# Split float32r projections in a cross attention stage, and combine weights brought by DMA in a mixture-of-experts stage

**Trace summary.** How to read it: one execution, slowest core, us unless ns; L and a number is a source line. 1 busy time by engine, 2 the same in 40 slices (tenths; PEclk the granted TensorE clock), 3 DMA queues, 4 the chain that set the end, 5 groups by cost and what they waited for, 6 DMA issues and landing times. The chain is left out here.

```text
span 1802.0 us, 35746 instructions
## 1 busy us (share of the span) xinstructions
PE 1599.3 (89%) x11762; PEld 1106.1 (61%) x11788; DVE 1364.8 (76%) x3356; ACT 1167.1 (65%) x2997; POOL 1032.5 (57%) x1380
## 2 busy tenths in 40 slices
PE   5999997599999778659999999999999999998565
PEld 3666665377777557625666666666666666666332
DVE  3777774667676658759988988988988988886685
ACT  3777774354545367447777777777777777764485
POOL 2444544156556547576666666666666666650287
PEclk9999999799999979979999999999999999999655
DMA  7200000000000000000000000000000000000000
GB/s 202 67 2 2 2 2 2 1 1 1 1 1 1 1 1 1 1 0 1 1 2 1 1 1 1 1 1 1 1 1 1 1 1 2 1 2 1 4 23 23
DMA packets 25896, 16.42 MB, mean 9 GB/s; under 512 B 4617, under 2 KB 25073, under 8 KB 25586
## 3 DMA queue, kind: packets, MB, share of 16 engines
q1 hardware_dynamic: 25714, 14.14, 2.9%
HBM read 12.04 MB, written 2.10 MB: 8 GB/s over the span
## 5 line engine op out<-in xcount | busy, mean ns | idle before, releaser
L1437 ACT ACTIVATE e_prob<-psum,e_neg_max 128x256 f32<-128x256 f32 x512 | 235.5, 471 | 193.5 <-DVE e_neg_max L1322 131.4
L1270 POOL TENSOR_TENSOR e_rs<-e_ssm,minus_half 128x8 f32<-128x8 f32 x192 | 339.9, 1770 | 16.0
L1322 DVE TENSOR_REDUCE e_neg_max<-psum 128x2 f32<-128x512 f32 x256 | 163.0, 679 | 74.9 <-PE psum L1515 74.9
L796 POOL TENSOR_TENSOR c_hid_part<-wg,c_hid_part 128x512 fp32r<-128x512 f32 x112 | 144.8, 1296 | 118.3 <-ACT c_hid_part L853 117.8
L1268 POOL TENSOR_SCALAR e_ssm<-e_ss 128x8 f32<-128x8 f32 x192 | 58.1, 303 | 253.3 <-DVE e_ss L1342 253.2
L1556 PEld LDWEIGHTS psum<-ident,e_qk 128*128 128x128 f32 x768 | 93.3, 141 | 128.2 <-issue 120.9
L1532 PE MATMUL psum<-ident,e_prob 128*128 128x128 f32 x1024 | 161.9, 281 | 7.9 <-DVE e_probT L1328 7.7
L371 ACT ACTIVATE a_prob<-psum,a_neg_max 128x128 f32<-128x128 f32 x512 | 139.2, 389 | 19.3 <-DVE a_neg_max L307 19.3
L1336 DVE TENSOR_SCALAR e_prob<-e_prob,e_rden 128x256 f32<-128x256 f32 x512 | 147.0, 351 | 4.5
L1515 PE MATMUL psum<-e_kT,e_qT 64*128 64x256 f32 x1024 | 145.9, 404 | 0.0
L1532 PEld LDWEIGHTS psum<-ident,e_prob 128*128 128x128 f32 x1024 | 112.7, 141 | 53.3 <-issue 53.0
(11 more groups left out here) (277 smaller groups left out, 3916.9 us busy)
## 6 DMA issues: line engine op xcount, KB each, us to landing
ctx_tok<-in_ctx SPq DMA_DIRECT2D x4, 512.0 KB, 8.0
out_dram<-f_xo SPq DMA_DIRECT2D x32, 64.0 KB, 1.5
x_tok<-in_x SPq DMA_DIRECT2D x4, 448.0 KB, 6.6
wkv<-in_L_xattn_Wkv SPq DMA_DIRECT2D x1, 1024.0 KB, 7.5
expert_of<-in_c_expert_of SPq DMA_DIRECT2D x1, 704.0 KB, 6.6
wg<-in_L_ffn_w_gate SPq DMA_DIRECT2D x1, 704.0 KB, 4.5
wu<-in_L_ffn_w_up SPq DMA_DIRECT2D x1, 704.0 KB, 5.7
wd<-in_L_ffn_w_down SPq DMA_DIRECT2D x1, 704.0 KB, 6.7
```

The lines of the kernel that those rows point to most:

```text
L796: nc.gpsimd.tensor_tensor(hidp[1][:, n % PARTS], hid[:, n % RING], hidp[0][:, n % PARTS].bitcast(F32), ALU.subtract).then_inc(hl_s, 1)
L1270: nc.gpsimd.tensor_tensor(rs[:, c], ssm[:, c], K.half[:, 0:8], ALU.pow).then_inc(rs_s, 1)
L1322: nc.vector.tensor_reduce(neg_max[:, b4, h0:h0 + 3:2], score[odd][:].rearrange("q (h k) -> q h k", h=2), AX, ALU.max, negate=True).then_in ...
L1437: last = nc.scalar.activation(prob[:, b4, h], score[odd][:, 256 * n:256 * n + 256], ACT.Exp, bias=neg_max[:, b4, h:h + 1], accum_out=den[: ...
```

**Starting point.**

| | before |
|---|---|
| median of three runs | 1800.4 us (1797.7 to 1800.56) |
| profiled execution: time, span | 1804.15 us, 1802.0 us |
| busy over the span: PE, DVE, ACT, POOL | 89%, 76%, 65%, 57% |
| DMA after the first two of 40 slices | at most 23 GB/s |
| gate activations of `experts` (L861), first and last start | 360.8 us, 615.7 us (112 chunks) |
| q projections of `cross_attention` (L1544, wq), first and last start | 772.8 us, 1588.9 us (32 elements) |
| DVE on the combine weights' three bf16 parts (L733 to L737), start to last start | 352.46 us, 354.03 us |
| transposes of the combine weights (L755), 32 in all | 3.59 us |
| a load of ctx, 512 KB, from issue to landing | 8.0 us |
| a load of wkv, 1024 KB, from issue to landing | 7.5 us |
| ACT copy and DVE product of 128x512 float32 | 0.61 us, 0.69 us |
| granted PE clock, whole span | 0.941 |

**Task.**

```python
# experts of layer 0; combine[t, e] is nonzero for the two best experts of token t
g = silu(einsum('td,edf->etf', x, w_gate)) * einsum('td,edf->etf', x, w_up)
y = einsum('te,etd->td', combine, einsum('etf,efd->etd', g, w_down))
return y + (silu(x @ sw_gate) * (x @ sw_up)) @ sw_down
...
# cross attention of layer 1: queries from x, keys and values from ctx and x
xn, ln = layernorm(ctx), layernorm(x)
q  = ln @ Wq                                     # [128, 1024]
kv = concat([xn @ Wkv, ln @ Wkv], axis=1)        # [256, 2048]
qn, kn = rmsnorm(q) * scale, rmsnorm(k)          # per head
attn = softmax(mask(qn @ kn.T))
return (attn @ v) @ Wout + bout
```

**Change tried.** In `cross_attention` the weights Wq and Wkv and the normalised, transposed inputs are split into a float32r part and a float32r remainder. The weights are split once, at the stage's start, by ACT and DVE; the inputs once per element, by POOL (which no longer makes the copy nT2). Each projection becomes three float32r matmuls. The ring of q and k chunks has 8 places of 512 instead of 12, two buffers lie in the place of the raw weights, and the mask row is picked out of a [32, 128] tile by a column of the identity.

In `route` the combine weights are no longer split in three bf16 parts: they are transposed in float32, copied to SBUF and written to DRAM, and the stage waits for the last of these writes. In `experts` SyncE reads them back, one row broadcast over the partitions of each expert's piece of a chunk (one or two pieces, 256 KB a chunk), into a ring of four tiles; VectorE reads that tile where it read PSUM, and the product L911 is gone. The down products stand four chunks behind instead of three, with rings of six parts instead of five.

```diff
 route:
-            then(nc.vector.tensor_copy(parts[:, :, 0:NE], comb[:]))
-            then(nc.vector.tensor_tensor(rest[:], comb[:], parts[:, :, 0:NE], ALU.subtract))
-            then(nc.vector.tensor_copy(parts[:, :, NE:2 * NE], rest[:]))
-            then(nc.vector.tensor_tensor(rest[:], rest[:], parts[:, :, NE:2 * NE], ALU.subtract))
-            nc.vector.tensor_copy(parts[:, :, 2 * NE:], rest[:]).then_inc(parts_s, 1)
...
+            for i in range(NG):
+                sp.wait_ge(rows_s[i % 2], i // 2 + 1)
+                sp.dma_start(K.comb_rows[:, 512 * i:512 * i + 512], rows[:, 512 * i:512 * i + 512]
+                             ).then_inc(K.comb_out, 16)
+            sp.wait_ge(K.comb_out, 16 * NG)
 experts:
-        RING, PARTS, BACK = 3, 5, 3
+        RING, PARTS, BACK = 3, 6, 4
...
+            for n in range(NG * NEC):
+                wait(sp, h_s, n - (WIDE - 1))
+                for k, lo, hi in pieces(n % NEC):
+                    sp.dma_start(wide[lo:hi, n % WIDE, :],
+                                 K.comb_rows[k, 512 * (n // NEC):512 * (n // NEC) + 512].partition_broadcast(hi - lo)
+                                 ).then_inc(wide_s[n % WIDE], 16)
...
-                            wait(dve, c_p, t * NEC + (j + 1))
-                            nc.vector.tensor_tensor(hid[:, n % RING], up[:, b], c_ps[b][:], ALU.mult).then_inc(h_s, 1)
+                            m = t * NEC + j
+                            wait(dve, wide_s[m % WIDE], arrivals[m])
+                            nc.vector.tensor_tensor(hid[:, n % RING], up[:, b], wide[:, m % WIDE], ALU.mult
+                                                    ).then_inc(h_s, 1)
...
-                        if j < NEC:
-                            wait(pe, h_s, t * NEC + max(j - 1, 0))
-                            nc.tensor.matmul(c_ps[b][:], K.expert_ofb[:, c:c + 128], K.combT[:, bass.ds(t * 512, 512)],
-                                             start=True, stop=True).then_inc(c_p, 1)
 cross_attention:
+                        nc.gpsimd.tensor_copy(nTp[0][:, i % 4], nT[:, b]).then_inc(nTh_s, 1)
+                        wait(pool, nTh_s, i + 1)
+                        nc.gpsimd.tensor_tensor(nTp[1][:, i % 4], nT[:, b], nTp[0][:, i % 4].bitcast(F32), ALU.subtract
+                                                ).then_inc(nTp_s, 1)
...
+                for k, (m, n) in enumerate(((0, 0), (0, 1), (1, 0))):
+                    last = nc.tensor.matmul(dst, nTp[m][:, i % 4, src], w_p[n][:, c0:c0 + 512],
+                                            start=(k == 0), stop=(k == 2))
...
-                        nc.tensor.matmul(proj[c % 2][:], nT[:, b2, src], w[:, c0:c0 + 512], start=True, stop=True
-                                         ).then_inc(qk_p, 1)
+                        product(proj[c % 2][:], i2, src, c0).then_inc(qk_p, 1)
...
-                            nc.tensor.matmul(proj[n % 2][:], nT2[:, b4, src], K.wkv1[:, c0:c0 + 512],
-                                             start=True, stop=True).then_inc(v_p, 1)
+                            product(proj[n % 2][:], i4, src, c0).then_inc(v_p, 1)
```

More of the change, by code:

```diff
@@ L79, in load_later @@
     load(K.route_in, K.order[:], A["c_order"].partition_broadcast(128))
-    load(K.route_in, K.expert_of[:], A["c_expert_of"])
     for b in range(0, NB, 8):
@@ L109, in load_later @@
                  A["L1_xattn_" + w].rearrange("(p o) -> p o", o=1))
-    load(K.wx1_in, K.wq1[:], A["L1_xattn_Wq"])
-    load(K.wx1_in, K.wkv1[:], A["L1_xattn_Wkv"])
+    load(K.wx1_in, K.w_raw[:, 0:INNER], A["L1_xattn_Wq"])
+    load(K.wx1_in, K.w_raw[:, INNER:3 * INNER], A["L1_xattn_Wkv"])
     load(K.wx1_in, K.wout[:], A["L1_xattn_Wout"].rearrange("(c p) d -> p c d", p=128))
@@ L139, in load_stage @@
     K.qg = sb("qg_scaled", [128, 1])
[L140 to L141 removed]
+    K.w_raw = sb("w_raw", [D, 3 * INNER])
     K.wout = sb("wout", [128, INNER // 128, D])
@@ L683, in route @@
         comb = sb("comb", [S, NB, NE])
[L684 to L687, removed]
+        rows = sb("rows", [NE, NB * S])
+        dv, shift_s, ex, comb_s, cT_p = sem("dve"), sem("shifted"), sem("exp"), sem("comb"), sem("cT_ps")
+        rows_s = [sem(f"rows{n}") for n in range(2)]
         block = ctx.enter_context(nc.Block())
@@ L694, in copy, with _ @@
         def copy(i, engine_copy):
-            engine_copy(K.combT[0:3 * NE, 512 * i:512 * i + 512], bank[i][0:3 * NE, 0:512])
+            engine_copy(rows[:, 512 * i:512 * i + 512], K.bank[i][0:NE]).then_inc(rows_s[i % 2], 1)
+        @block.sync
+        def _(sp):
+            for i in range(NG):
[3 more added lines that the diff above has]
+            sp.wait_ge(K.comb_out, 16 * NG)
         @block.vector
@@ L730, in _ @@
             then(nc.vector.reciprocal(inverse[:], total[:]))
-            then(nc.vector.scalar_tensor_tensor(out=comb[:], in0=comb[:], scalar=2.5, in1=over(inverse[:]),
-                                                op0=ALU.mult, op1=ALU.mult))
-            then(nc.vector.tensor_copy(parts[:, :, 0:NE], comb[:]))
-            then(nc.vector.tensor_tensor(rest[:], comb[:], parts[:, :, 0:NE], ALU.subtract))
-            then(nc.vector.tensor_copy(parts[:, :, NE:2 * NE], rest[:]))
-            then(nc.vector.tensor_tensor(rest[:], rest[:], parts[:, :, NE:2 * NE], ALU.subtract))
-            nc.vector.tensor_copy(parts[:, :, 2 * NE:], rest[:]).then_inc(parts_s, 1)
+            nc.vector.scalar_tensor_tensor(out=comb[:], in0=comb[:], scalar=2.5, in1=over(inverse[:]),
+                                           op0=ALU.mult, op1=ALU.mult).then_inc(comb_s, 1)
             for i in range(0, NG, 2):
@@ L751, in _ @@
         def _(pe):
-            pe.wait_ge(parts_s, 1)
+            pe.wait_ge(comb_s, 1)
             for i in range(NG):
                 for n in range(4):
-                    last = nc.tensor.transpose(bank[i][0:3 * NE, 128 * n:128 * n + 128], parts[:, 4 * i + n, :],
-                                               K.identb[:])
+                    last = nc.tensor.transpose(K.bank[i][0:NE, 128 * n:128 * n + 128], comb[:, 4 * i + n, :],
+                                               K.ident[:])
                 last.then_inc(cT_p, 1)
@@ L781, in experts @@
         rstd = sb("rstd", [S, 4])
-        g_ps, u_ps, c_ps, yT_ps, y_ps = K.bank[0:2], K.bank[2:4], K.bank[4:6], K.bank[6], K.bank[7]
-        g_p, u_p, c_p = sem("gate_ps"), sem("up_ps"), sem("comb_ps")
+        WIDE = 4
+        wide = sb("wide", [128, WIDE, 512])
+        g_ps, u_ps, yT_ps, y_ps = K.bank[0:2], K.bank[2:4], K.bank[6], K.bank[7]
+        g_p, u_p, wide_s = sem("gate_ps"), sem("up_ps"), [sem(f"wide{n}") for n in range(WIDE)]
         g_s, u_s, h_s, d_p = sem("gate"), sem("up"), sem("hid"), sem("down_ps")
@@ L787, in experts, with pieces, _ @@
         block = ctx.enter_context(nc.Block())
+        def pieces(j):
+            c = 128 * j
+            cuts = sorted({c, c + 128} | {FE * k for k in range(NE) if c < FE * k < c + 128})
+            return [(lo // FE, lo - c, hi - c) for lo, hi in zip(cuts, cuts[1:])]
+        arrivals = [0] * (NG * NEC)
+        for n in range(NG * NEC):
+            arrivals[n] = (arrivals[n - WIDE] if n >= WIDE else 0) + 16 * len(pieces(n % NEC))
+        @block.sync
+        def _(sp):
+            for n in range(NG * NEC):
+                wait(sp, h_s, n - (WIDE - 1))
[3 more added lines that the diff above has]
+                                 ).then_inc(wide_s[n % WIDE], 16)
         @block.gpsimd
@@ L821, in body @@
                             wait(dve, u_s, n + 1)
-                            wait(dve, c_p, t * NEC + (j + 1))
-                            nc.vector.tensor_tensor(hid[:, n % RING], up[:, b], c_ps[b][:], ALU.mult).then_inc(h_s, 1)
+                            m = t * NEC + j
+                            wait(dve, wide_s[m % WIDE], arrivals[m])
+                            nc.vector.tensor_tensor(hid[:, n % RING], up[:, b], wide[:, m % WIDE], ALU.mult
+                                                    ).then_inc(h_s, 1)
                         else:
                             nc.vector.tensor_tensor(hid[:, n % RING], u_ps[b][:], gate[:, b], ALU.mult).then_inc(u_s, 1)
-                    if j == 4 and live(t - 1, NG):
+                    if j == 5 and live(t - 1, NG):
                         i = t - 1
@@ L836, in body @@
                             nc.vector.bn_aggr(mv[:, n], bn[:, n]).then_inc(agg, 1)
-                    if j == 5 and live(t - 1, NG):
+                    if j == 6 and live(t - 1, NG):
                         i = t - 1
@@ L861, in body @@
                         nc.scalar.activation(gate[:, j % 2], g_ps[j % 2][:], ACT.Silu).then_inc(g_s, 1)
+                    n = t * NJ + j - 1
+                    if live(n, NG * NJ) and t < NG + (j == 0):
+                        first(n)
                     if j == 3 and live(t - 1, NG):
@@ L1180, in cross_attention @@
     NC = 6
```

(63 more changed lines are left out.)

42 lines of the change are left out of this document (16 added, 26 removed).

**After the run.** Run time went down by 1.4%.

The changed kernel takes 1775.33 us (median of four runs, 1774.14 to 1775.88) against 1800.48 us before: a ratio of 0.9862, 95% interval 0.9845 to 0.9879, so 25 us off where 68 were forecast, and outside the forecast range.

The account below looks back on a forecast made before the run. TensorE was taken to bind both the experts and the cross attention, until VectorE binds. 1800.4 - 50 (cross attention) - 25 (experts) + 7 (fixed costs) gave about 1732 us, 8 times in 10 between 1708 and 1758.

Parts of the forecast that it names:

- 50 us off the cross attention: Cross attention: cheaper projections were to save 58 us over 32 elements, taken as 50 us.
- the new period of 24.5 us: Cross attention: an element falls from 26.3 to 24.5 us, above VectorE's 23.2 us busy; VectorE then 95% busy.
- The figures for the period: Cross attention: an element takes 26.3 us (816.1 us over 31 steps), with VectorE busy 88%, or 23.2 us.
- VectorE's order as tied to TensorE's: Cross attention: VectorE would be 95% busy and its order tied to TensorE's, so 50 us was taken instead of 58.
- The price of a projection: Cross attention: a float32 projection takes 0.86 us, a float32r triple 0.68; ten projections an element save 1.8 us.
- 25 us for the dropped bf16 product: Experts: without the spread product a chunk falls from 2.29 to 2.04 us; 112 chunks save about 25 us.
- The strongest way to a slower kernel: Experts: broadcasts take 4 us a chunk, 88 chunks 352 us instead of 255; kernel near 1854 us; slower 0.04.
- The fixed costs: Splitting weights before cross attention, plus 5 us; route's DRAM write and wait, less dropped bf16 parts, plus 2 us.

**Why the prediction was wrong.**

**The main cause.** The forecast took 50 us off the cross attention, and the stage gave 10.4 us. The period here is the time from one of the stage's 32 elements to the next. The forecast reasoned that TensorE was busy 199 of 200 us there, that ten projections an element would save 1.8 us of it, and that the new period of 24.5 us stayed above VectorE's busy time of 23.2 us, so that TensorE would go on binding. The step that failed is this last one: a sum of busy time was taken for the floor. What sets the period now is a ring that changes between the two engines: TensorE's transposes, output product and first scores (6.71 us), VectorE (2.69), TensorE (3.57), VectorE (13.70), together 26.67 us. One of the ten projections stands on it. Before the change the first of these stretches took 6.86 us, so the same ring would have been about 26.8 us long (an estimate: 6.86 and the other three). TensorE's own work, 26.97 us, lay just above it and hid it, with a period of 27.10 us; so cheaper projections could pay only about 0.4 us an element: some 0.3 us before the ring took over, and some 0.15 us on the ring itself. With the new cross attention put alone into the kernel before, the kernel took 1790.5 us and the period was the same 26.67 us.

Two more runs of the changed kernel show what binds. With one matmul in place of three for every projection, TensorE's busy time fell by 3.9 us an element, and the period by 0.53 us, from 26.67 to 26.14; the kernel took 1758.4 us. With seven of the eight matmuls of the output product left out, which stand wholly on the ring, 1.56 us of work went away and the period fell by 1.56 us, to 25.11, and the kernel to 1726.4 us. What a shorter stretch of VectorE would give was not tried.

The figures for the period were a little off as well: 26.3 us was the mean over the filling and draining elements too, the settled period was 27.10 us, and 88% of that is 24.0 us of VectorE, not 23.2. With these the sum still leaves room (25.3 us against 24.0), so this is not where it failed.

**The sign that was there.** The trace before had VectorE waiting 2.29 us in every element for its first scores, at the same place as after the change (2.17 us); the first and last of these lines also bound the 6.86 us above:

```profile
1119.23 0.63 PE L1532 MATMUL psum<-ident,e_prob 128*128 128x128 f32 x4
...
1124.48 1.29 DVE L1322 TENSOR_REDUCE e_neg_max<-psum 128x2 f32<-128x512 f32 x2 [2.29 <-PE psum L1515]
1126.09 0.69 DVE L1328 COPY e_probT<-psum 128x512 f32<-128x512 f32 x1 [0.33 <-PE psum L1532]
```

An engine with 12% of idle time that is for the most part one wait for another engine, ahead of a long busy run, can be half of a ring; its busy time can't be taken as its floor. The prediction spoke of VectorE's order as tied to TensorE's and took 8 us off its 58 for it; the stage gave 48 us less than the 58.

**The price of a projection.** Forecast was 0.68 us for three float32r matmuls against 0.86 for one float32, 0.18 us saved. TensorE's work fell by 1.3 us an element, 0.13 us a projection. The 0.68 us came from the experts, where float32r matmuls followed each other every 0.227 us; in the cross attention they did so every 0.236 us, so a triple took 0.71 us. Why is open; the granted clock was 1.00 in both. This term was too large by 16 us over 32 elements, but the ring had ended the gain before it could count.

**The experts.** Forecast were 25 us for the dropped bf16 product that spread the combine weights, measured 17.0. Its price was right: from one gate activation to the next, the median chunk that had it went from 2.31 to 2.04 us. Its count was not: the forecast gave the saving to 112 chunks, but only 88 had the product, and the other 24 took 2.04 us before and after. 88 times 0.27 us is about 24 us, so this hardly changed the sum; but these chunks gave only 16.9 us. What the forecast had no term for is that VectorE's product, now with both inputs in SBUF, and GpSimd's subtraction held each other up; TensorE waited 6.9 us for VectorE there. With the product's second input in PSUM again the stage took 4.9 us less and the kernel 1767.9 us. Where the last 2 us or so went is open. The Trainium skill, "SBUF — State Buffer", section "Who interferes with whom", says that a VectorE instruction with two SBUF inputs contends with a GpSimd instruction that reads SBUF, and that the order of issue decides which of the two blocks. The durations here agree: up to 1.78 us for a product of 0.69, up to 1.80 us for a subtraction of 1.30, so that either engine was held up.

**The broadcasts.** The strongest way to a slower kernel was that the broadcasts of the combine weights go through only one chunk of 256 KB in 4 us. A whole chunk in one transfer landed in 3.3 us (median), with up to four chunks asked for ahead, some 100 GB/s ran through the experts, and VectorE waited for them 0.6 us in all. The rival didn't happen.

**The fixed costs.** Forecast were 7 us more, measured about 3. The route stage took 2.7 us more (forecast 2; in three other kernels with the same route stage it was 1.0 us). The start of the cross attention took 0.5 us more (forecast 5): splitting the weights ran from 744.5 to 749.0 us, but the mask row, once prepared on a single partition in 2.28 us behind a fill of 1.80 us, now takes 0.21 us on 32 partitions. The prediction had no term for that part of the change.

Together: 40 us too much for the cross attention and 8 for the experts, 4 too many for fixed costs, which leaves 44 us; the time was 43 us above the forecast.

**What to carry to other kernels.**

Where one engine is busy 99% and the next 88%, the second one's busy time is not the floor that appears when the first gets cheaper: look for the one long wait of the second engine in each round, follow the chain from its end to its next start, and count how much of the work to be saved stands on that chain. Shortening work on the chain pays in full (here 1.56 us for 1.56), work beside it turns into waits (0.53 us for 3.9, with one of ten projections on the chain). When an operand moves from PSUM to SBUF, look at what GpSimd reads at the same time, and when an instruction is moved earlier, look at what each of its inputs was waiting behind.

**What the runs showed of the hardware.**

The Trainium skill, "Perfetto Trace Analysis", section "Optimization Strategy", says that the same gap repeating on the engine that should be saturated can mean that SBUF or PSUM ran short. This case's trace has such gaps on TensorE, 0.42 and 0.45 us in every element, and both are transposes into a PSUM bank that VectorE has still to empty; all eight banks are taken in this stage, and whether a second bank for either would close the ring more loosely was not tried.

A VectorE product of 128x512 with both inputs in SBUF took 0.69 us when it met no GpSimd work and up to 1.78 us beside GpSimd's subtraction; with one input in PSUM all of them took 0.69 us, and the subtraction stayed at 1.35 us or less.
